# A ternary feed-forward layer: ScalarE's copy moved ahead of an activation, two more weight pieces quantised in the middle stage

**Trace summary.** How to read it: one execution, slowest core, us unless ns; L and a number is a source line. 1 busy time by engine, 2 the same in 40 slices (tenths; PEclk the granted TensorE clock), 3 DMA queues, 4 the chain that set the end, 5 groups by cost and what they waited for, 6 DMA issues and landing times.

```text
span 577.1 us, 9397 instructions; the slowest of 8 cores (570.1 to 577.1 us)
## 1 busy us (share of the span) xinstructions
PE 538.9 (93%) x3228; PEld 270.2 (47%) x3228; DVE 389.8 (68%) x565; ACT 291.2 (50%) x357; POOL 109.4 (19%) x115
## 2 busy tenths in 40 slices
PE   5788999999999999987999999976999999999997
PEld 0476677776444444433443444332444444444443
DVE  6788888863999944557675667999464473735634
ACT  3678899988447778864566887202201102020100
POOL 7000000000000486766760000001101001010100
PEclk9799999999999999998999999996999999999999
DMA  8989999869799997322024992047636446363411
GB/s 217 191 240 309 311 289 315 293 207 286 238 296 331 347 338 248 118 74 73 3 73 149 301 339 88 4 131 156 179 112 146 145 75 186 105 147 125 95 74 73
DMA packets 21918, 107.17 MB, mean 186 GB/s; under 512 B 3014, under 2 KB 3014, under 8 KB 14576
## 3 DMA queue, kind: packets, MB, share of 16 engines
q1 hardware_dynamic: 15844, 86.79, 45.9%
q0 software_dynamic: 5728, 19.69, 14.9%
q10 hardware_dynamic: 300, 0.09, 0.1%
HBM read 92.19 MB, written 16.78 MB: 189 GB/s over the span
## 4 chain that ended last, share of the span: by engine, by line
PE 55%; DMA 14%; DVE 8%; DVEq 8%; ACT 7%; issue 6%; SPq 1%; ACTq 0%; POOLq 0%
PE pX L1467 10%; PE pY L1467 9%; PE pW L1467 7%; PE pW L1304 7%; PE pQ L1467 5%; DMA kr<-w 5%; PE pY L1280 5%; DMA p<-w 5%; DVEq L1160 3%; DMA scr_yw<-yws 3%; PE pX L1418 2%; PE pY L1418 2%; PE pQ L1418 2%; DVEq L1183 2%; PE pW L1418 2%
## 5 line engine op out<-in xcount | busy, mean ns | idle before, releaser
L637 POOL DMA_DIRECT2D xr<-scr_yw x16 | 13.7, 854 | 223.4 <-ACT xr L857 221.8
L1304 PE MATMUL pW<-woT,yT 128*128 128x512 bf16 x240 | 54.2, 379 | 0.3 <-ACT yws L729 0.3
L967 DVE TENSOR_TENSOR u<-xn,gm 128x1024 bf16<-128x1024 f16 x80 | 49.5, 684 | 0.3 <-issue 0.2
L1280 PE MATMUL pY<-PP,u 128*128 128x128 bf16 x640 | 40.3, 225 | 0.9 <-ACT yT L722 0.9
L857 ACT ACTIVATE xr<-xr,sb,sa 128x1024 f32<-128x1024 f32 x16 | 19.8, 1240 | 41.1 <-DMA xr<-x 41.1
L1280 PEld LDWEIGHTS pY<-PP,u 128*128 128x128 bf16 x640 | 37.9, 101 | 1.2 <-issue 0.9
L851 ACT ACTIVATE fold<-pW 128x512 f32<-128x512 f32 x4 | 2.4, 597 | 66.1 <-PE pW L1467 66.1
L1304 PEld LDWEIGHTS pW<-woT,yT 128*128 128x128 bf16 x240 | 22.7, 98 | 25.4 <-issue 0.5
L594 POOL DMA_DIRECT2D scr_yw<-yws x16 | 8.8, 551 | 129.0 <-ACT yws L729 129.0
L851 ACT ACTIVATE fold<-pQ 128x512 f32<-128x512 f32 x4 | 2.4, 597 | 54.3 <-PE pQ L1467 54.3
L611 POOL TENSOR_TENSOR ss<-w1q 128x512 fp8e4<-128x512 fp8e4 x16 | 19.7, 1229 | 52.2 <-DVE w1q L1049 43.1
(11 more groups left out here) (219 smaller groups left out, 1139.6 us busy)
## 6 DMA issues: line engine op xcount, KB each, us to landing
p<-w SPq DMA_DIRECT2D x16, 1024.0 KB, 6.8
g<-w SPq DMA_DIRECT2D x15, 1024.0 KB, 9.8
kr<-w SPq DMA_DIRECT2D x14, 1024.0 KB, 13.7
gx<-x SPq DMA_DIRECT2D x16, 512.0 KB, 7.5
scr_yw<-yws POOLq DMA_DIRECT2D x16, 512.0 KB, 8.6
xr<-x SPq DMA_DIRECT2D x16, 512.0 KB, 4.3
xr<-scr_yw POOLq DMA_DIRECT2D x16, 512.0 KB, 5.4
out<-xr SPq DMA_DIRECT2D x15, 512.0 KB, 2.8
```

Source lines behind the costliest of these rows:

```text
L637: gp.dma_start(xr[i][:, :], scr_yw.ap()[e * 128:(e + 1) * 128, :], accum_op=ALU.add).then_inc(d_acc[i], 16)
L967: dv.tensor_tensor(u[c % 2][k][:, :], xn[c % 4][:, :], gm[k][:, :], ALU.mult)
L1280: te.matmul(pY[:, bs], u[c % 2][k][:, bs], PP[c % 2][:, k * 128:(k + 1) * 128], start=(k == 0 and b == 4 * hb), stop=False)
L1304: inst = te.matmul(pO[i][:, hf * 512:(hf + 1) * 512], yT[i % 2][:, b * 128:(b + 1) * 128], woT[:, q:q + 512], start=(b == 0), stop=(b == 7))
```

**Timings so far.**

| what | value |
|---|---|
| median of 3 runs | 577.6 us (577.41 to 577.86) |
| profiled execution, time / span | 578.73 us / 577.1 us (cores 570.1 to 577.1) |
| TensorE, VectorE, ScalarE busy | 93%, 68%, 50% of the span |
| quads | about 203 to 311.5 us; 8 matmuls in 1.73 us |
| batch 3 | 311.5 to 366.6 us |
| final quads | from 366.6 us |
| granted TensorE clock, 367 to 405 us | 0.87 of full speed |
| granted TensorE clock, 311 to 367 us and 405 to 577 us | 1.00 |
| 32 matmuls from 395.06 us / 32 from 411.64 us | 9.68 us / 6.91 us |
| quad with a piece, start of one `u3t` to the next on VectorE (289.09 to 296.97 us) | 7.88 us |
| in it: threshold test, or | 1.54 us, 1.36 us |

**Computes.**

```python
xn = layernorm(x)                                  # x: (8, 2048, 1024)
def ternary(w):
    s = max(mean(abs(w)), 1e-8)
    return clip(round(w / s), -1, 1)
def ssm(x):                                        # state-space scan, then W_out
    u = layernorm(x); y = scan(u, log_A, B, C, D, log_dt)
    return x + y @ W_out.T + b_out
def ffn(x):
    h = gelu(x @ ternary(W1).T + b1)               # W1: (4096, 1024)
    return h @ ternary(W2).T + b2                  # W2: (1024, 4096)
out = xn + ssm(xn) + ffn(xn)
```

**Modification.** ScalarE's copy of the next quad's p1 is placed ahead of the activation of `u3t`. Seven pieces are quantised in the quads in place of five, and there are six staging places in place of five; the order of places and the waits ahead of the loads follow from that. VectorE's part of a piece is split in two: the threshold test stands ahead of the `c21t` addition, the or stays at the quad's end. The reduction of the absolute sums moves from the end of quad 5 into quad 6.

```diff
-W2_SLOT = [0, 1, 2, 0, 0, 0, 3, 4, 0, 3, 4, 0, 3, 4, 0, 3]
+W2_SLOT = [0, 1, 2, 0, 1, 0, 0, 0, 3, 4, 5, 0, 3, 4, 5, 0]
-QUANT_AT_QUAD = {7: 0, 8: 1, 10: 2, 12: 3, 14: 4}
+QUANT_AT_QUAD = {7: 0, 8: 1, 9: 2, 10: 3, 11: 4, 12: 5, 14: 6}
...
-          at("p2_4", 2048, F32, a_XT + 8192)]
+          at("p2_4", 2048, F32, a_XT + 8192), at("p2_5", 2048, F32, a_XT + 16384)]
...  # loads of the second matrix (SyncE)
-                    elif p == 3:
-                        sy.wait_ge(s_q2, 1)
-                    elif p == 4:
-                        sy.wait_ge(s_q2, 4)
-                    elif p == 5:
-                        sy.wait_ge(s_q2, 5)
-                    elif p in (6, 7):
+                    elif p in (8, 9, 10):
                         sy.wait_ge(s_p3, NG)
                     else:
-                        sy.wait_ge(s_q2, p - 2)
+                        last = max(k for k in range(p) if W2_SLOT[k] == W2_SLOT[p])
+                        sy.wait_ge(s_q2, last + 1)
...  # quads, ScalarE
                     if g == 12:
-                        ac.wait_ge(s_q2, 3)
+                        ac.wait_ge(s_q2, 5)
+                    if g + 1 < NG:
+                        copy_p1(g + 1)
                     ac.wait_ge(s_c22, g + 1)
                     gelu_part(2, 2 * g + 1, u3t[:, :])
-                    if g + 1 < NG:
-                        copy_p1(g + 1)
...  # quads, VectorE
-                def quant2(p):
+                def quant2_above(p):
                     cs = slice(p * 2048, (p + 1) * 2048)
-                    wc = slice(p * 512, (p + 1) * 512)
                     b = W2_SLOT[p]
                     dv.wait_ge(d_p2[b], 16 * use_of(W2_SLOT, p))
                     dv.tensor_scalar(w2qu[:, cs], p2[b][:, :], thr[:, 5:6], ONE8,
                                      ALU.is_gt, ALU.mult)
+
+                def quant2_below(p):
+                    wc = slice(p * 512, (p + 1) * 512)
                     dv.drain()
                     dv.wait_ge(s_sg, p + 1)
                     dv.scalar_tensor_tensor(w2qw[:, wc], sign_of(p)[:, :].bitcast(U32),
...
                     if g + 1 < NG:
                         make_u2(g + 1)
+                    if g == Q_TOT2:
+                        dv.wait_ge(s_ab2, NP)
+                        dv.tensor_reduce(tot[:, 1:2], ab2[:, :], AX.X, ALU.add).then_inc(s_tot2, 1)
+                    if g in QUANT_AT_QUAD:
+                        quant2_above(QUANT_AT_QUAD[g])
                     dv.wait_ge(s_p4, g + 1)
...
-                    if g == Q_TOT2 - 1:
-                        dv.wait_ge(s_ab2, NP)
-                        dv.tensor_reduce(tot[:, 1:2], ab2[:, :], AX.X, ALU.add).then_inc(s_tot2, 1)
...
                     if g in QUANT_AT_QUAD:
-                        quant2(QUANT_AT_QUAD[g])
+                        quant2_below(QUANT_AT_QUAD[g])
```

More of the change, by code:

```diff
@@ L355, in build_nc @@
         d_ws = [sem(f"d_ws{i}") for i in range(6)]
-        d_p2 = [sem(f"d_p2_{i}") for i in range(5)]
+        d_p2 = [sem(f"d_p2_{i}") for i in range(6)]
         d_yw = [sem(f"d_yw{i}") for i in range(2)]
@@ L1127, in _ @@
                     if g in QUANT_AT_QUAD:
-                        quant2(QUANT_AT_QUAD[g])
+                        quant2_below(QUANT_AT_QUAD[g])
                 dv.wait_ge(s_gelu, NF + 4 * NG)
                 for p in range(N_IN_QUADS, NP):
-                    quant2(p)
+                    quant2_above(p)
+                    quant2_below(p)
                 def b_sum(dst, in0, in1, op, part, parts):
```

**Effect.** Change in run time: -2.5%.

The changed kernel takes 562.84 us (median of 4 runs, 561.6 to 564.89); the kernel before, in the same comparison, 577.73 us (577.41 to 578.32). The ratio is 0.9745, 95% interval 0.9714 to 0.9775: faster by 14.9 us. The profiled execution took 562.62 us, its slowest core 561.0 us (cores 556.9 to 561.0). One execution among all the runs, 630.76 us of the kernel with five staging places, had four cores at a granted clock of 0.85 to 0.90 and is left out of that kernel's median.

What follows compares the result with a forecast made beforehand. TensorE was taken to be held back by VectorE in the sixteen quads and by its late sums behind them; gains of 5 + 9.6 + 2.4 = 17 us led to 560.6 us, range 554 to 569.

Steps and rivals of the forecast that it cites:

- The case against: Quads 7 to 12: two more pieces and a wait for ScalarE's sign hold each at 8 us or more; 581 us, slower 0.05.
- the wait for ScalarE's sign: In quads 7 to 12, VectorE waits for ScalarE's sign in place of its copy; no separate size given.
- The pace of a quad: VectorE's quad with a piece falls from 7.88 to about 6.5 us without the 1.4 us wait, against TensorE's 6.04.
- The gain in the quads: In the sixteen quads, 1 to 3 us of TensorE's old 7.3 us of waits stay, so 5 us gained.
- The reduction's new place: VectorE no longer waits for the reduction at the end of quad 5; counted within the 5 us.
- The stream behind the quads: Two pieces fewer behind the quads end it 2 x 3.39 = 6.8 us earlier, a little more with a fourth place.
- The first final quad: The last fold is ready about when TensorE comes to it; some 9.6 of 10.5 us of waits go.
- The clock behind that wait: The 32 matmuls after the first final quad's waits regain 2.4 of the 2.8 us lost to a lower granted clock.

**Why the prediction was right, and where its terms were off.**

**The main cause.** The 14.9 us come from two stages. In the sixteen quads VectorE no longer stands 1.4 us for ScalarE's copy, and TensorE's waits for VectorE's `u3t` fall from 7.3 to 1.8 us on the slowest core; the quads take 99.7 us in place of 108.3. In the first final quad TensorE's waits for VectorE (the sums of the second matrix, and the fold queued behind them) fall from 10.5 to 3.0 us, because nine pieces are left behind the quads and not eleven, and each takes 3.4 us. With the copy alone put into the kernel before, the time was 573.3 us (ratio 0.9913): quads of 102.0 us in place of 106.9 (medians of the cores), the final quad's waits untouched. With the whole change but the copy, 572.78 us (ratio 0.9890): quads of 108.2 us, but the way to p3 (from the start of the first final quad to its sixth product, p3) 7.5 us shorter.

**The two need each other.** With everything else in place, the copy's position is worth (0.9890 - 0.9745) x 577.73 = 8.4 us; alone it was worth 5.0. Seven pieces in place of five make each of six quads in a row as slow as VectorE is: 7.98 us without the copy's move, 6.50 with it, and TensorE needs 6.04. The case against had such quads held at 8 us or more, and 581 us; the wait for ScalarE's sign that it named came, but at no more than 0.4 us in each of five quads. Where the quads did take 7.98 us, without the copy's move, the time was 572.78 us, because the shorter final quad came all the same.

**The pace of a quad: right, in part by luck.** The prediction took VectorE's quad from 7.88 to about 6.5 us by leaving out the 1.4 us wait; 6.50 us was measured. It let 1 to 3 us of TensorE's waits in the quads stay; 1.8 us stayed. But that needed a move to which it gave no value (the threshold test, below): without it 4.7 us stayed.

**The gain in the quads: too small, 5 us for 8.6 on the slowest core.** The failed step was to price the old loss by the waits alone. Behind the longest of them, 2.33 us, the granted clock of the kernel before stood at 0.51 of full speed from 270.6 to 274.0 us, and eight matmuls took about 1.6 us more than their usual 1.73. TensorE's timeline there, and the stretch (start and end, length, TensorE busy with its matmuls, granted clock, DMA share and GB/s):

```profile
270.65 1.86 PE L1418 MATMUL pX<-t,w1q 128*128 128x512 f16 x4 [2.33 <-DVE u3t L1104]
272.31 1.91 PE L1418 MATMUL pX<-xT,ss 128*128 128x512 f16 x4
```

```profile
270.60:274.00 3.40, 3.35 (x8) 0.51 0.00 0
```

In the changed kernel, with no wait over 0.4 us in the quads of its slowest core, the granted clock was 1.00 through them, so that loss went too. The wait's length alone does not settle it: on three of the eight cores of the kernel before the clock stayed at 1.00 behind the same 2.33 us. Another 1.2 us on the slowest core were two waits near the quads' start (0.7 and 0.5 us), which several cores did not have.

**A move that the prediction gave no value.** VectorE's threshold test of a piece was put ahead of the `c21t` addition. With it put back next to the or, and all else changed, the time was 566.23 us (ratio 0.9783) and the quads 102.8 us: 3.1 us more, with 4.7 us of TensorE's waits for `u3t` in place of 1.8. Ahead of the addition the test fills VectorE's wait for p4 (1.04 us where VectorE has caught up), and in four of the six quads in a row it starts between two of GpSimd's additions and not beside one. The reduction's new place, which the prediction did count, is worth less: put back, VectorE stood 2.8 us again, but TensorE only 0.49, and the quads grew by 0.7 us.

**The stream behind the quads: right.** Two pieces less were to bring 2 x 3.39 = 6.8 us, "a little more with a fourth place in rotation". By the medians of the cores the last test stood 29.6 us behind the quads' end and not 37.2, 7.6 us less. With five staging places in place of six the ratio was 0.9745 as well, but the pieces came 3.52 us apart and not 3.36, and the way to p3 grew by 1.4 us: the fourth place is that little more.

**The first final quad: 7.8 us of the 9.6 predicted.** The failed step was that the last fold would be ready about when TensorE comes to it. The prediction's own terms did not give that: a stream that ends 6.8 us earlier leaves 3.7 of the 10.5 us, and "a little more" would have had to be 2.8 us. TensorE asks for that fold at p3, 17.3 us into the quad. VectorE's four sums of 8.7 us, its smaller ones and two folds ended at 379.74 us, 42.2 us after the last piece (337.49), and the quad began at 359.49: 20.3 us into it, so 3.0 us of waiting stay. In VectorE's queue the fold stands behind the last of the four sums, which by the code only the product after p3 needs; a kernel with the two exchanged was not run.

**The clock behind that wait: 0.9 us of the 2.4 predicted on the slowest core.** It still ran p3 and p4 in 8.75 us, 9.68 before; five of the eight cores ran them in 6.9 us, and the median of the cores gained 2.7. The Trainium skill ("TensorE: Matmul & The Clock Gate", section "What's actually happening") gives two levels, 1.2 and 2.4 GHz; the rows agree, with a granted clock of 0.50 from 395.0 to 398.5 us, behind the old wait, and 1.00 at the end of those products.

**The sum.** On the slowest cores 8.6 + 7.8 + 0.9 us, less some 1.2 us by which the quads began later in this execution, make the 16.1 us between the spans of 577.1 and 561.0; 17 were predicted. The medians of the runs differ by 14.9 us, and 562.84 us lies inside 554 to 569. The mechanism was right; that the total came so near is partly luck, for the terms missed by 3.6 us one way and by 1.8 and 1.5 us the other.

What stays open: how the 3.4 us that the two smaller moves bring together split between them, since the intervals of those runs overlap; only the stages tell them apart. What makes the clock fall behind a wait on one core and not on another is open too.

**What to carry to other kernels.**

When an engine waits 1.4 us in every round for a copy whose input is already there (in one quad of the kernel before since 289.60 us, and the copy began at 291.36), look at what stands ahead of the copy in its queue: here an activation that waited for the very engine that needed the copy. Work moved into a stage pays if that stage's slow engine has had its waits taken out first: the pieces without the copy's move gained 6.4 us, the copy alone 5.0, everything together 14.7. Before counting on a wait to vanish, find the first instruction that needs the result and count back from it, and put a piece of independent work ahead of a wait, not behind it.

**What the runs showed of the hardware that was not expected.**

VectorE's threshold test and its or, when they start while a GpSimd addition runs, last about as if they ran after it and not beside it. The test of 128x2048 f32 into uint8 takes 1.28 us. In the changed kernel one starts at 259.49 us together with a GpSimd addition of 1.09 us and takes 2.18:

```profile
259.49 2.18 DVE L1066 TENSOR_SCALAR w2q<-p,thr 128x2048 uint8<-128x2048 f32 x1
259.49 1.09 POOL L597 TENSOR_TENSOR ss<-w1q 128x512 fp8e4<-128x512 fp8e4 x1
```

With the test moved to the quad's end, it started 0.56 us into such an addition of 1.10 us and took 1.61: 1.07 us from the addition's end. The or takes 0.75 us behind the quads and 1.35 to 1.62 us where it starts beside one. VectorE's additions that read PSUM are not lengthened: the one at 265.44 us, 0.02 us after a GpSimd addition began, took its usual 0.69. The Trainium skill ("SBUF — State Buffer", section "SBUF: two separate sides") says that the two engines share a pair of ports that one holds for a whole instruction while the other is blocked, for VectorE operations of certain kinds; these rows agree with that. The prediction took both lengths from rows of before, where this wait was already in them, and did not ask where in the quad the test stands.
